# A cross-attention and mixture-of-experts kernel: another order of the first stage, 24 fewer identity products, and the first two w1 blocks taken by high parts and low parts in turns

**Trace summary.** The page is one execution under the profiler, slowest core; times in us unless marked ns, Lnnn a source line. Parts: engine busy times, 40 slices in busy tenths (PEclk is TensorE's granted clock), DMA queues, the critical chain, the costliest instruction groups (busy, mean ns, idle before and its releaser), DMA issues.

```text
span 393.8 us, 5410 instructions
## 1 busy us (share of the span) xinstructions
PE 386.3 (98%) x1912; PEld 305.6 (78%) x1912; DVE 337.0 (86%) x576; ACT 201.2 (51%) x260; POOL 73.4 (19%) x94
## 2 busy tenths in 40 slices
PE   7999999999999999999999999999999999999996
PEld 6636538888888888888888788888888888888885
DVE  8799889899999769899999987897997784929982
ACT  3769844454847524652682842438475234434730
POOL 8638600021300001272432001020000010110000
PEclk9999999999999999999999999999999999999999
DMA  8997059367816485168204898755064975460112
GB/s 301 414 408 322 3 184 373 138 211 141 157 27 215 163 297 182 53 121 154 46 2 142 302 319 265 200 108 107 2 215 140 306 233 123 76 130 9 55 53 107
DMA packets 27437, 66.98 MB, mean 170 GB/s; under 512 B 2160, under 2 KB 2192, under 8 KB 27280
## 3 DMA queue, kind: packets, MB, share of 16 engines
q1 hardware_dynamic: 23888, 54.01, 38.5%
q0 software_dynamic: 3456, 12.58, 16.8%
q10 hardware_dynamic: 64, 0.02, 0.0%
HBM read 49.83 MB, written 4.19 MB: 137 GB/s over the span
## 4 chain that ended last, share of the span: by engine, by line
PE 80%; DVE 15%; issue 2%; DMA 1%; POOL 0%; ACT 0%; POOLq 0%; DVEq 0%
PE ps L1694 44%; PE ps L1667 33%; DVE bn L855 4%; DVE hT_lo L935 2%; DVE w_lo L1061 2%; DVE xres L926 2%; DVE xres L1146 2%; PE ps L1453 1%; DMA xres<-in_x_dram 1%; PE ps L1429 1%; DVE a_lo L1118 1%; PE ps L1491 0%; DVE q_bias L1174 0%; DVE mvx L857 0%; PE ps L1441 0%
## 5 line engine op out<-in xcount | busy, mean ns | idle before, releaser
L700 ACT ACTIVATE w_hi<-raw 128x1024 fp32r<-128x1024 f32 x88 | 88.0, 1052 | 36.8 <-DVE raw L1074 19.4
L1061 DVE TENSOR_TENSOR w_lo<-raw,w_hi 128x1024 fp32r<-128x1024 f32 x88 | 103.4, 1216 | 0.9 <-ACT w_hi L700 0.3
L1694 PE MATMUL ps<-hT_hi,w_hi 128*128 128x512 f32 x256 | 99.9, 390 | 0.2 <-DVE w_lo L1061 0.2
L1694 PE MATMUL ps<-hT_lo,w_hi 128*128 128x512 f32 x256 | 99.7, 389 | 0.0
L1694 PE MATMUL ps<-hT_hi,w_lo 128*128 128x512 f32 x256 | 99.7, 389 | 0.0
L1667 PE MATMUL ps<-w_hi,a_hi 128*128 128x512 f32 x224 | 87.5, 391 | 0.3 <-DVE w_lo L1061 0.2
L1667 PE MATMUL ps<-w_hi,a_lo 128*128 128x512 f32 x224 | 87.2, 389 | 0.0
L1667 PE MATMUL ps<-w_lo,a_hi 128*128 128x512 f32 x224 | 87.2, 389 | 0.0
L789 ACT ACTIVATE act_f<-ps,b1T 128x512 f32<-128x512 f32 x32 | 22.1, 690 | 106.6 <-PE ps L1694 106.6
L534 POOL DMA_DIRECT2D raw<-raw x24 | 21.3, 1041 | 191.1 <-DMA raw<-in_L_ffn_w_dram 124.6
L1694 PEld LDWEIGHTS ps<-hT_hi,w_hi 128*128 128x128 f32 x256 | 48.1, 188 | 10.5 <-issue 0.7
(11 more groups left out here) (160 smaller groups left out, 377.1 us busy)
## 6 DMA issues: line engine op xcount, KB each, us to landing
raw<-in_L_ffn_w_dram SPq DMA_DIRECT2D x64, 512.0 KB, 5.1
raw<-raw POOLq DMA_DIRECT2D x24, 512.0 KB, 6.5
raw<-in_ctx_dram SPq DMA_DIRECT2D x16, 512.0 KB, 12.2
xres<-in_x_dram SPq DMA_DIRECT2D x8, 512.0 KB, 10.2
out_dram<-xres SPq DMA_DIRECT2D x16, 256.0 KB, 3.9
b2row<-in_L_ffn_b_dram SPq DMA_DIRECT2D x4, 512.0 KB, 6.6
gate_rows<-in_L_ffn_gate_w_dram SPq DMA_DIRECT2D x1, 1536.0 KB, 18.3
small<-in_L_xattn_x_scale_dram ACTq DMA_DIRECT2D x2, 0.0 KB
```

The source lines that it names most:

```text
L700: nc.scalar.activation(w_hi[n % SLOTS][:, 2 * c:2 * c + 2, :], region(q)[:, 2 * c:2 * c + 2, :], ACT.Copy).then_inc(w_hi_ready, 1)
L1061: V.tensor_tensor(w_lo[n % SLOTS][:, 2 * c:2 * c + 2, :], region(n % QUARTERS)[:, 2 * c:2 * c + 2, :], w_hi[n % SLOTS][:, 2 * c:2 * c + 2, ...
L1694: last = T.matmul(ps[:, G1_BANK + f % 2, :], w[q % SLOTS][:, k % TT, fs], h[:, k, :], start=n == 0, stop=n == 3 * KT - 1)
```

**Timings so far.**

| | before |
|---|---|
| median of 3 runs | 395.66 us |
| the profiled execution's own time | 395.53 us |
| its span in the trace | 393.8 us |
| PE (TensorE matmul) busy | 386.3 us (98%) |
| DVE (VectorE) busy | 337.0 us (86%) |
| ACT (ScalarE) busy | 201.2 us (51%) |
| POOL (GpSimd) busy | 73.4 us (19%) |
| granted TensorE clock, mean of the span (1.0 is full, 2.4 GHz) | 1.0 |
| idle before PE's products with w1 (L1694) and w2 (L1667), all pairs | 0.2 and 0.3 us |

**Task.**

```python
# x (2, 512, 1024), ctx (2, 1024, 1024), f32; 3 experts, the top 2 are used
def fake_quant(x, scale, zp):
    q = clip(round(x / scale + zp), 0, 255)
    return (q - zp) * scale
x = x + fake_quant(layernorm(x)) @ fake_quant(ctx)          # per batch
h = layernorm(x)
ratio = mean|h[153:]| / (mean|h[:153]| + 1e-8)               # per batch
scores = softmax(concat[h, ratio] @ gate_w + gate_b)         # per token
top_val, top_idx = top_k(scores, 2); top_val = top_val / (sum(top_val) + 1e-8)
for i in range(2):
    j = top_idx[:, 0, i]              # the FIRST token of a batch picks its experts
    out_i = act_j(h @ w1[j] + b1[j]) @ w2[j] + b2[j]         # tanh, gelu or silu
    moe = moe + top_val[..., i] * out_i
x = x + moe
```

**Change tried.** It alters which engine quantizes or copies which tile, the PSUM banks of the small results, the order of the lists of GpSimd, ScalarE, VectorE and TensorE up to the first expert product, and the waits that go with the banks. `keep_busy(WARM_GAP)` (8 products) goes, and `WARM_LAST` is 8 in place of 24. Blocks 0 and 1 of the first pair are written out: two k tiles of high-part products (4 matmuls) or of low-part products (2 matmuls) at a time, the blocks in turns, with waits on the high and the low chunk apart. In the second pair `h_lo(1, 3)` comes after `w_lo_quarter(q + 10)`.

```diff
--- before.py
+++ after.py
@@ -36,17 +36,17 @@
 QX = 4
 FILL_ORDER = {"dve": [0, 1, 2],
               "pool": [3, 4, 5, 6, 7, 8]}
-CTX_ORDER = {"act": [1, 2, 8, 9, 10, 12],
-             "dve": [7],
-             "pool": [0, 3, 4, 5, 6, 14, 11, 13, 15]}
-Q1_ORDER = {"act": [0, 1, 3, 5, 6],
+CTX_ORDER = {"act": [2, 4, 8, 12, 13],
+             "dve": [1, 6, 7],
+             "pool": [0, 3, 5, 9, 11, 10, 14, 15]}
+Q1_ORDER = {"act": [0, 1, 3, 4, 5],
             "dve": [2],
-            "pool": [4, 7]}
-Q1T_ORDER = {"act": [0, 2, 4, 5, 6],
-             "dve": [1, 3, 7]}
-H_ORDER = {"act": [2],
+            "pool": [6, 7]}
+Q1T_ORDER = {"act": [0, 1, 2, 4, 5, 6, 7],
+             "dve": [3]}
+H_ORDER = {"act": [0, 1],
            "dve": [],
-           "pool": [0, 1, 3]}
+           "pool": [2, 3]}
 
 
...
-Q1T_BANK = [1, 0, 4, 5, 6, 7, 6, 3]
-CONST_BANK = 4
-GATE_BANK = 7
-ATT_BANK = [[6, 2, 4, 0], [4, 0, 2, 6]]
-COL_BANK = [1, 7]
-ROW_BANK = [0, 6]
-B1T_BANK = 4
-HT_BANK = [[2, 2, 6, 2], [2, 4, 4, 4]]
-LOGIT_BANK = 6
-TURN_BANK = [2, 4]
-RATIO_BANK = [2, 0]
+Q1T_BANK = [3, 1, 2, 3, 5, 4, 3, 6]
+CONST_BANK = 1
+GATE_BANK = 6
+ATT_BANK = [[4, 0, 2, 6], [4, 0, 2, 6]]
+COL_BANK = [7, 3]
+ROW_BANK = [3, 6]
+B1T_BANK = 2
+HT_BANK = [[0, 6, 2, 6], [2, 4, 4, 4]]
+LOGIT_BANK = 2
+TURN_BANK = [7, 4]
+RATIO_BANK = [7, 0]
...
 WARM_FIRST = 34
 WARM_NEXT = 30
-WARM_GAP = 8
 WARM_WAIT = 10
-WARM_LAST = 24
+WARM_LAST = 8
 REGION = [0, 1, 2, 3, 0, 3, 0, 0, 1, 2, 3]
...
             quant_ctx(0)
             x_rstd(2, 2)
             quant_ctx(3)
-            quant_ctx(4)
             quant_ctx(5)
-            quant_ctx(6)
             x_rstd(4, 2)
-            quant_x(4)
+            quant_ctx(9)
             h_power(0)
             h_offset(0)
-            h_tile(0)
+            quant_ctx(11)
+            quant_ctx(10)
             h_power(1)
             h_offset(1)
-            h_tile(1)
+            quant_ctx(14)
+            quant_ctx(15)
             h_power(2)
             h_offset(2)
-            quant_ctx(14)
-            quant_ctx(11)
+            h_tile(2)
             h_power(3)
             h_offset(3)
             h_tile(3)
-            quant_ctx(13)
             x_rstd(6, 2)
-            quant_ctx(15)
+            quant_x(6)
             quant_x(7)
...
             load_q1T(0)
-            quant_ctx(1)
+            load_q1T(1)
+            load_bias()
             quant_ctx(2)
-            load_bias()
             quant_x(3)
             load_q1T(2)
+            quant_ctx(4)
             row_term(0)
             col_term(0)
             quant_ctx(8)
+            quant_x(4)
             quant_x(5)
-            quant_ctx(9)
-            quant_ctx(10)
             load_q1T(4)
+            load_q1T(5)
+            h_tile(0)
             quant_ctx(12)
+            quant_ctx(13)
             split_h(0, 0)
-            load_q1T(5)
+            h_tile(1)
             sum_h(0, 0)
-            h_tile(2)
             sum_h(0, 1)
+            col_term(1)
             split_h(0, 1)
+            gate_logits()
             sum_h(0, 2)
             split_h(0, 2)
+            split_h(0, 3)
             sum_h(0, 3)
-            split_h(0, 3)
-            quant_x(6)
-            gate_logits()
             load_q1T(6)
-            col_term(1)
+            load_q1T(7)
             gate_exp(0, FIRST, 1)
             row_term(1)
             w_hi_chunk(0, 0)
...
             x_offset()
             x_stats(2)
             x_stats(3)
+            quant_ctx(1)
             gate_weights()
-            load_q1T(1)
             q1_scales(2, 2)
             quant_x(2)
             term_constants()
             load_q1T(3)
+            quant_ctx(6)
             quant_ctx(7)
             split_row_term(0)
             x_stats(4)
+            x_stats(5)
             split_col_term(0)
-            x_stats(5)
+            q1_scales(4, 2)
             attn_add(0, 0)
-            q1_scales(4, 2)
             h_stats(0)
             attn_add(0, 1)
             h_stats(1)
             attn_add(0, 2)
             h_stats(2)
+            attn_add(0, 3)
             h_lo(0, 0)
-            attn_add(0, 3)
             h_stats(3)
             x_stats(6)
+            x_stats(7)
             h_lo(0, 1)
-            x_stats(7)
+            q1_scales(6, 2)
             h_lo(0, 2)
+            h_lo(0, 3)
             tokens_abs(0)
-            q1_scales(6, 2)
-            h_lo(0, 3)
             router_bias(0)
-            load_q1T(7)
+            split_col_term(1)
             turned_scores()
             score_steps(FIRST)
-            split_col_term(1)
             choose_experts(0)
             split_row_term(1)
             attn_add(1, 0)
             attn_add(1, 1)
-            h_stats(4)
+            attn_add(1, 2)
             w_lo_chunk(0, 0)
+            attn_add(1, 3)
             w_lo_chunk(0, 1)
             w_lo_chunk(1, 0)
             w_lo_chunk(1, 1)
-            attn_add(1, 2)
-            attn_add(1, 3)
+            h_stats(4)
             for p in range(PAIRS):
...
                 late_lo(p, 3)
+                w_lo_quarter(q + 10)
                 if p == 1:
                     h_lo(1, 3)
-                w_lo_quarter(q + 10)
...
-                if i == 2:
+                if i == 1:
+                    pe.wait_ge(inv1_ready, 1)
+                elif i == 2:
                     pe.wait_ge(b1T_ready, 1)
                 elif i == 4:
                     pe.wait_ge(x1_ready, 1)
                 elif i == 6:
-                    pe.wait_ge(logitT_ready, 1)
+                    pe.wait_ge(hT_lo_ready, 6)
...
-                if (b, t) == (0, 0):
+                if (b, t) == (0, 2):
+                    pe.wait_ge(row_hi, 2)
+                elif (b, t) == (0, 3):
                     pe.wait_ge(gw_ready, 1)
-                elif (b, t) == (0, 3):
-                    pe.wait_ge(row_hi, 2)
                     pe.wait_ge(col_hi, 2)
                 elif (b, t) == (1, 0):
-                    pe.wait_ge(x1_ready, 3)
+                    wait_q1T(pe, 5)
                 elif (b, t) == (1, 1):
-                    pe.wait_ge(x1_ready, 4)
-                elif (b, t) == (1, 2):
-                    pe.wait_ge(exp_in, 1)
+                    pe.wait_ge(hT_lo_ready, 2)
                 elif (b, t) == (1, 3):
                     pe.wait_ge(row_hi, 4)
-                    pe.wait_ge(col_hi, 4)
+                    pe.wait_ge(exp_in, 1)
 
...
                 if (b, k) == (1, 0):
-                    pe.wait_ge(hT_lo_ready, 6)
+                    pe.wait_ge(x1_ready, 3)
                 for i in (k, k + 1):
...
                 elif (b, t) == (0, 1):
-                    pe.wait_ge(hT_lo_ready, 2)
+                    pe.wait_ge(x1_ready, 4)
+                elif (b, t) == (0, 2):
+                    pe.wait_ge(logitT_ready, 1)
+                    pe.wait_ge(col_hi, 4)
                 elif (b, t) == (0, 3):
                     pe.wait_ge(hT_lo_ready, 4)
...
                 pe.wait_ge(small_in, 16 * SMALL)
-                pe.wait_ge(inv1_ready, 1)
                 T.transpose(ps[:, B1T_BANK, 0:NE * KT], b1n[:], ident[0:NE * KT, 0:NE * KT]).then_inc(b1T_ps, 1)
...
             turn_gate_weights()
-            keep_busy(WARM_GAP)
             transpose_q1(0)
             keep_busy(WARM_WAIT)
             transpose_q1(1)
             turn_bias()
             keep_busy(WARM_LAST)
             codes_product(0, 0, 0)
+            codes_product(0, 1, 0)
             codes_product(0, 0, 1)
-            codes_product(0, 1, 0)
-            column_sums(0, 0)
+            codes_product(0, 1, 1)
+            codes_product(0, 0, 2)
             codes_product(0, 1, 2)
-            codes_product(0, 1, 1)
             transpose_q1(2)
             transpose_q1(3)
             codes_product(0, 0, 3)
-            codes_product(0, 0, 2)
+            column_sums(0, 0)
+            codes_product(0, 1, 3)
             row_sums(0)
             column_sums(0, 2)
-            codes_product(0, 1, 3)
+            codes_product(0, 0, 5)
+            codes_product(0, 0, 6)
+            codes_product(0, 1, 6)
             codes_product(0, 1, 4)
             column_sums(0, 4)
-            codes_product(0, 0, 5)
+            codes_product(0, 2, 0)
+            codes_product(0, 1, 7)
...
+            codes_product(1, 0, 5)
+            transpose_h(0, 1)
+            codes_product(1, 0, 6)
+            codes_product(1, 1, 0)
+            column_sums(1, 6)
+            gate_product(0, 0)
+            codes_product(1, 1, 3)
+            codes_product(1, 0, 2)
+            codes_product(1, 1, 4)
+            codes_product(1, 1, 5)
+            transpose_h(0, 2)
+            codes_product(1, 0, 7)
+            transpose_h(0, 3)
+            codes_product(1, 1, 6)
+            codes_product(1, 0, 1)
+            codes_product(1, 1, 7)
+            transpose_q1(6)
+            codes_product(1, 1, 2)
+            codes_product(1, 1, 1)
             sum_abs(0)
-            transpose_q1(6)
```

(122 more changed lines are left out.)

**Predicted.** TensorE, 98% busy, was taken as the bound, so only the first expert product's start could move: about 1.0 us sooner, plus 0 to 0.2 us from the later h_lo. Forecast 394.6 us, 80% between 393.2 and 396.2.

**Outcome.** About level: a run takes 0.21% less time than it did.

| | before | after |
|---|---|---|
| median, 14 runs each | 395.78 us | 394.64 us (394.21 to 395.79) |
| ratio after / before | | 0.9979, 95% interval 0.9969 to 0.9988 |
| profiled execution: own time, span | 395.53, 393.8 us | 394.21, 392.5 us |
| TensorE busy | 386.3 us | 386.1 us |
| granted TensorE clock, mean of the span | 1.0 | 1.0 |

By the ratio the change is worth 0.8 us (0.0021 x 395.8), 0.5 to 1.2 us by the interval; the two medians lie 1.1 us apart, and the two profiled executions 1.3 us. Fewer identity products left the granted clock at 1.0, 2.4 GHz, throughout.

The account below looks back on a forecast made before the run.

Parts of the forecast that it names:

- The sum of 1.0 us: At the first expert product: attention products end near 58.0 us, the product starts there, about 1.0 us sooner than 59.05.
- TensorE gets two code products, 0.8 us, ahead by 20 us: First stage: with context tiles landing until about 20 us, TensorE is counted about two code products, 0.8 us, ahead by then.
- the later h_lo of tile 7 touches a stage without waits to speak of: Second pair, last w2 quarter: moving h_lo behind the low parts brings 0 to 0.2 us.
- the weight side is freed by high parts: First expert products need only w1's high part, so they can start about 57.65 us, 1.4 us earlier; low parts are hidden.
- The other side: Before the expert choice: transposes wait for h_lo and sum_h, TensorE loses 1 to 2 us, w1's load moves too; 396.8 us.

**Why the prediction came out right in total and wrong in two terms.**

**The measured outcome and its main cause.** The kernel went from 395.78 to 394.64 us, ratio 0.9979. The gain comes from two small parts, not from the reordered stage. The old kernel with only the first two expert blocks in turns (a few high-part products of one block, then of the other, the low parts behind them) and the later h_lo of tile 7 (h_lo makes the low part of a tile of h) took 394.35 us where the old kernel took 395.35 (ratio 0.9972, 0.9956 to 0.9989), at least as good as the full change. The new lists with 24 identity products fewer, alone, took 396.68 us against 395.61 (ratio 1.0029), so they cost 1.1 us. Of the two parts, the later h_lo has the gain that was shown by itself: 394.82 us against 395.32 (ratio 0.9982, 0.9967 to 0.9997). It works where a small sum on VectorE in the second pair takes 2.4 us in place of 0.4: the pair then took 86.18 to 86.38 us with the old order and 85.54 to 85.89 with the new one. The turns alone in the old kernel gave 0.9995 (0.9981 to 1.001), nothing that can be told from zero; in the new kernel they are what repays the lists' loss, since without them it took 396.9 us. Lists and turns together, with h_lo at its old place, took 394.88 us against 395.32 (0.996 to 1.0), so the turns repay the 1.1 us at least. In the new kernel the share of the later h_lo isn't seen in the times: the ratio was 0.998 with it put back, 0.9979 and 0.9982 with it moved.

**Time, range and direction: held.** 394.6 us was forecast, 393.2 to 396.2, and a change within 0.5%; 394.64 us and 0.2% were measured. The sum of 1.0 us came out near the measured 0.8, with terms in it that were wrong and offset one another, which is luck. All of it was to come from an earlier first expert product, since nothing behind it could move; of the 1.3 us between the two profiled executions, that start gave 0.54 (58.51, was 59.05), and the second pair gave 0.83.

**Step that failed: TensorE gets two code products, 0.8 us, ahead by 20 us, since identity products go, and keeps that lead, so that the attention products end near 58.0.** They ended at 58.51 us, 0.29 sooner than before. With all 24 identity products put back the kernel took 394.56 us; code products began 1.40 us later, but the row sums stood at 18.02 instead of 17.96 us and the first expert product at 58.56 instead of 58.51. The missing identity products are worth 0.05 us. By 20 us TensorE had started 20 matmuls of code products where the old kernel had started 18, which is one product ahead and not two; with the identity products put back it was 20 as well, so that this lead is the new order's. The prediction had the reason in hand, that the removed products filled time before data that come at their old time, and then still counted 0.8 us for what the new order did with that time. That gain was in part given back before the expert blocks: the changed kernel quantizes, turns and sums in an order that brought the absolute sums, which open the choice of the experts, 1.1 us later, and its attention products end where those of the old lists can end too (58.46 us as the start of the expert products with the old lists, 58.51 with the new).

**Step that failed in size: the later h_lo of tile 7 touches a stage without waits to speak of, 0 to 0.2 us.** The move alone measured 0.5 us by the medians, 0.7 by the ratio (0.1 to 1.3). The summary of waits showed 0.2 us there for the old kernel, and was read as the whole cost. The starts of TensorE's products show more: 221.00 to 221.61 us and 221.61 to 221.91, where 0.23 us is the rule, 0.45 us over it in all, and two smaller steps of 0.11 and 0.26 us, ahead of it in the same pair, by which the old kernel fell back against the new one, 0.8 us together. The chain that ended last ran over VectorE from 195 to 221 us in that profile, and was the sign to look: where such a chain leaves a TensorE that is 98% busy for over 25 us, VectorE has little or no slack.

**Step that held: the weight side is freed by high parts.** The first high part was expected to begin at 57.0 to 58.2 us, the choice at most 0.5 us later than before; they came at 57.11 and 0.5 us later (in a second profile of the changed kernel, whose first stage was late as a whole, the high part began at 58.91). With eight high products first, the low parts' delay is invisible. With the two blocks back in the common loop TensorE waited 0.92 and 0.73 us for low parts, and the kernel took 396.9 us. So the turns are worth about 2.0 us in the new kernel (102.36 against 104.70 us at the first product with w2, less 0.37 us by which the attention products had ended later), as they hide the delay that its own lists make; the old lists had almost none to hide (0.25 us).

**The other side.** The danger was put at 396.8 us: transposes wait for VectorE's h_lo and ScalarE's sum_h, and TensorE loses 1 to 2 us before the choice. The choice did move later, by 0.5 us, and the new lists with neither of the other parts took 396.68 us. But the wait behind it was another: in that profile TensorE waited 1.7 us for low parts of w1, in the expert blocks, and no transpose is among its waits. The turns, which hide the low parts, averted this.

**What stays open.** How often VectorE's small sum takes 2.4 us in place of 0.4 in unprofiled runs isn't seen, so the share of the h_lo order in each run isn't either. The changed kernel's first expert product came at 58.51 us in one profile and at 60.45 in another, in which TensorE waited 0.88 us for a context tile that landed late. The profiles point to new lists that are more exposed to a late tile: where GpSimd began context tile 3 at 15.45 and 16.01 us with the old lists, the first expert product came at 59.27 and 59.52 us; where it began it at 16.04 and 16.25 us with the new ones, at 60.08 and 60.45. Two profiles each, with other late transfers in them, don't settle it.

**What to carry to other kernels.**

Filler work in front of waits can be removed without loss or gain, as the 24 identity products here (0.05 us). Before counting it, find the first later instruction whose release doesn't depend on it, and see whether that one moves. When an operand is split into a high and a low part made one after the other, take the products of the first part ahead across two output blocks, which hides the second part's making; that pays as much as the second part is late, and little where it is on time. Read a nearly full engine by the distance of its starts and by the chain, not by its summed waits: 0.2 us in the summary was 0.8 us in the starts.

**What the runs showed of the hardware.**

The same VectorE sum of 128x256 elements took 0.42 or 0.43 us in four profiles and 2.29 to 2.40 us in six, and what GpSimd did at the time differs between the two groups. In the kernel before it stood at 176.09 to 178.49 us; GpSimd's timeline of the same stretch:

```profile
175.20 1.77 POOL L534 DMA_DIRECT2D raw<-raw  x2 [2.84 <-DVE w_lo L1061]
176.37 1.84 POOL L487 TENSOR_SCALAR b2row<-xres,h_rstd,h_shift 128x1024 f32<-128x1024 f32 x1
```

The sum ended 0.28 us after GpSimd's h tile (178.21). With the h_lo order alone moved in the old kernel, VectorE's sum and GpSimd's timeline were:

```profile
176.25 0.43 DVE L1102 SCALAR_TENSOR_TENSOR act_f<-act_f 128x256 f32<-128x256 f32 x1
```

```profile
176.49 1.77 POOL L534 DMA_DIRECT2D raw<-raw  x2 [3.96 <-DMA raw<-raw]
177.65 2.06 POOL L487 TENSOR_SCALAR b2row<-xres,h_rstd,h_shift 128x1024 f32<-128x1024 f32 x1
```

GpSimd's h tile began after the sum, and the sum took 0.43 us; a later VectorE instruction, over 128x1024, took 2.25 us in place of 1.59 instead. The Trainium skill, page "SBUF — State Buffer", section "Who interferes with whom", states that a VectorE instruction with two SBUF inputs contends with a GpSimd instruction that reads SBUF, and that the one that issues first keeps the shared ports for its whole instruction while the other blocks. Both inputs of this sum are in SBUF, and 2.40 against 0.43 us agrees with the blocking. The order doesn't agree by the recorded starts: the sum's stands 0.28 us ahead of the h tile's (176.09, 176.37), and it was the sum that took longer; which instruction had the ports, the trace doesn't show.

The alignment that decides it is seen in all ten profiles. In the six with a long sum GpSimd issued the two transfers that stand ahead of its h tile 0.9 to 1.0 us before the sum began, released by a low part of VectorE; in the other four it issued them 0.2 to 0.3 us after, released by a transfer that landed later. About 1.2 us of alignment thus decides 2.0 us of this sum, 1.5 us of VectorE's lateness, and with the old h_lo order 0.7 to 0.9 us of the kernel.

The same may be at work in the first stage. After the change a VectorE instruction on 128x1 elements took 0.99 us, where it had taken 0.15 us before, and ended together with GpSimd's quantization of a context tile (14.18 to 15.96 us). VectorE's timeline after the change:

```profile
14.97 0.99 DVE L1183 TENSOR_TENSOR qc<-qp 128x1 f32<-128x1 f32 x1
15.89 0.14 DVE L1184 TENSOR_SCALAR qc<-qp 128x1 f32<-128x1 f32 x1
```

The kernel before has two others of this kind, also ahead of the copy of q1T that the row sums wait for:

```profile
14.87 0.76 DVE L1189 TENSOR_TENSOR tm<-classes 128x1 f32<-128x1 f32 x1
...
16.21 1.09 DVE L1196 SCALAR_TENSOR_TENSOR tm<-tm,qc 128x1 f32<-128x1 f32 x1
```

After the change these two took 0.14 and 0.21 us. In the kernel before, they end within 0.02 us of two of GpSimd's quantizations (14.43 to 15.63 us, and from 16.11 us). That GpSimd holds these small instructions is read from their ends alone; no run was made for it.
